# Moving weight folding, first fetches and first expert loads across stage barriers in a fused audio tower

### What does this kernel compute?

```python
# attention1 (x: layernorm of h)
q, k, v = x @ Wq.T, x @ Wk.T, x @ Wv.T
decay   = sigmoid(x @ Wd.T + bd)
scores  = (q @ k.T) * scale * exp(log(decay + 1e-8)[None, :] * clip(dist - 1, 0)) * (dist > 0)
h       = h + (scores @ v) @ Wo.T * out_scale
# ffn1 (x: layernorm of h), 32 experts, top 4, 256 places for each expert
w, idx  = top_k(softmax(x @ gate_w.T), 4);  w = w / w.sum()
buf[e, slot] = x[token]
y[e]    = (silu(buf[e] @ w_gate_up[e][:, :128]) * (buf[e] @ w_gate_up[e][:, 128:])) @ w_down[e]
h       = h + scatter_add(y * w) + shared_expert(x)
```

### Which lines change?

- The folding of attention1's weights (transposes, four products, copies) moves from the head of attention1 into ffn0's first block, behind the last batch's ranks on TensorE and behind the last turned copy on ScalarE; TensorE waits for it ahead of ffn0's tiles.
- The fetches of `ys` for batches 0 and 1 move from behind the barrier (and behind the clearing of the semaphores) to the end of ffn0's SyncE stream.
- The weights of ffn1's first four experts are loaded by SyncE at the start of attention1, and their rows of `xe` at its end, once all scatters have landed.
- In attention1's steps 0 and 1 VectorE takes batch 0's retention, second normalization, choice and placing ahead of the parts for later batches, TensorE forms batch 0's ranks sooner, and ScalarE its gate exponentials sooner.
- At the end the reads of `out` wait only for experts that add to `out`, and all are issued before the reads of `acc`.

```diff
@@ ffn0, first block, ScalarE (turn_out, then the part below; a later block: gelu table, padding stores, tiles)
             turn_out(1)
             with act.Fori(2, B) as b:
                 turn_out(b)
+            act.wait_ge(g.attention1_in, g.ATTENTION1_IN)
+            act.mul(g.nbd[:, :], g.nbd[:, :], -1.0).then_inc(g.turned_out, 1)
+            act.copy(g.wvo[:, :, D], g.wd[:, :])
+            act.wait_ge(g.turned, 1)
+            act.copy(g.woT[:, :, :], chunks(pF)).then_inc(g.turned_out, 1)
...
+            act.mul(g.wqk[:, :, :], chunks(pB[0]), D ** -0.5).then_inc(g.turned_out, 1)
+            act.wait_ge(g.turned, 4)
+            act.copy(g.wvo[:, :, 0:D], chunks(pF)).then_inc(g.turned_out, 1)
@@ ffn0, tiles, SyncE
             for r in range(RING):
                 sp.wait_ge(y_out[r], 16 * (TILES0 // RING))
+            fetch_rows(sp, g, ys, 0, 0)
+            fetch_rows(sp, g, ys, 1, 1)
@@ ffn0, tiles, TensorE
             pe.wait_ge(w_in, W_IN)
+            pe.wait_ge(g.turned_out, 5)
@@ attention1, SyncE
+            sp.dma_start(swg[:, :, :], ...).then_inc(sw_in, 16)
+            sp.dma_start(swd[:, :], ...).then_inc(sw_in, 16)
             for s in g.ffn1_sems.values():
                 sp.sem_clear(s)
-            fetch(0, 0)
-            fetch(1, 1)
-            sp.dma_start(swg[:, :, :], ...).then_inc(sw_in, 16)
-            sp.dma_start(swd[:, :], ...).then_inc(sw_in, 16)
+            for e in range(RING1):
+                load_weights1(sp, g, w, e, e, g.ffn1_sems[f"w_in{e}"])
...
             run_steps(sp, step)
+            for q in range(HELD_ROWS):
+                sp.wait_ge(scattered[q], 16 * 2 * K * (B // HELD_ROWS))
+            for e in range(RING1):
+                load_rows1(sp, g, xe, e, e, g.ffn1_sems[f"x_in{e}"])
@@ attention1, VectorE
+                if k == 0:
+                    weigh(s, k)
+                    shift_first(s, k)
+                    add_rows(s, k)
+                    add_retention(s, k)
+                    decay_gate(s, k)
+                    mask_weights(s, k)
+                    return
+                if k == 1:
+                    scale_second(s, k)
+                    weigh(s, k)
+                    shift_first(s, k)
+                    add_rows(s, k)
+                    add_retention(s, k)
+                    decay_gate(s, k)
+                    choose(s, k)
+                    place(At(2), 2)
+                    shared_product(s, k)
+                    mask_weights(s, k)
+                    return
@@ ffn1, SyncE
-            for e in range(RING):
-                load(e, e, True)
...
-            for r in range(RING):
-                sp.wait_ge(added[r], 16 * CT * E // RING)
...
+            for r in (0, 2):
+                sp.wait_ge(added[r], 16 * CT * E // RING)
             for c in range(CHUNKS):
-                sp.dma_start(wide(even, c), chunk(out, c)).then_inc(even_in[c % HELD], 16)
-                sp.dma_start(wide(odd, c), chunk(acc, c)).then_inc(odd_in[c % HELD], 16)
+                sp.dma_start(wide(even, c), chunk(out, c)).then_inc(even_in[c], 16)
+            for r in (1, 3):
+                sp.wait_ge(added[r], 16 * CT * E // RING)
+            for c in range(CHUNKS):
+                sp.dma_start(wide(odd, c), chunk(acc, c)).then_inc(odd_in[c], 16)
```

More of the change, by code:

```diff
@@ L37 @@
 I1 = 128
+RING1 = 4
 C_DCT, C_COS, C_SIN, C_ID = 0, 512, 512 + N, 512 + 2 * N
@@ L875, in _ @@
                 sp.dma_start(g.wd[:, :], w["L1_attn_Wd"].rearrange("a (c p) -> p (a c)", p=128)).then_inc(g.attention1_in, 16)
-            g.ATTENTION1_IN = 16 * (len(loads) + 1)
+            assert g.ATTENTION1_IN == 16 * (len(loads) + 1)
         @block.tensor
@@ L917, in _ @@
                     turn(b + 2, (b + 2) % SLOTS)
+            pe.wait_ge(g.attention1_in, g.ATTENTION1_IN)
+            for c in range(DC):
+                for r in range(DC):
+                    mm = pe.transpose(pF[:, D * c + 128 * r:D * c + 128 * r + 128],
+                                      g.wraw[:, 3, r, 128 * c:128 * c + 128], ident)
+            mm.then_inc(g.turned, 1)
+            for c in range(DC):
+                mm = pe.transpose(pR[:, E1 * c:E1 * c + E1], g.graw[:, 128 * c:128 * c + 128], ident[0:E1, 0:E1])
+            mm.then_inc(g.turned, 1)
+            for half in range(DC):
+                for c in range(DC):
+                    mm = pe.matmul(pB[0][:, D * half:D * half + D], g.wraw[:, 1, c, 128 * half:128 * half + 128],
+                                   g.wraw[:, 0, c, :], start=(c == 0), stop=(c == DC - 1))
+            mm.then_inc(g.turned, 1)
+            pe.wait_ge(g.turned_out, 2)
+            for half in range(DC):
+                for c in range(DC):
+                    mm = pe.matmul(pF[:, D * half:D * half + D], g.wraw[:, 2, c, 128 * half:128 * half + 128],
+                                   g.woT[:, c, :], start=(c == 0), stop=(c == DC - 1))
+            mm.then_inc(g.turned, 1)
         @block.scalar
@@ L1430, in step @@
                     sp.wait_ge(y_added, k + 4)
-                    fetch(k + 5, 1 - s.par)
+                    fetch_rows(sp, g, ys, k + 5, 1 - s.par)
                 if s.gone:
@@ L1438, in _, with ranks @@
             run_steps(sp, step)
+            for q in range(HELD_ROWS):
+                sp.wait_ge(scattered[q], 16 * 2 * K * (B // HELD_ROWS))
+            for e in range(RING1):
+                load_rows1(sp, g, xe, e, e, g.ffn1_sems[f"x_in{e}"])
         @block.tensor
         def _(pe):
[L1443 to L1464, removed]
+            def ranks(k):
+                pe.wait_ge(hots_set, k)
+                pe.matmul(psm[0:HT, 0:E], g.upb[:, :], hots[:, 0, :], start=True, stop=True)
+                pe.matmul(psm[0:HT, E:2 * E], g.upb[:, :], hots[:, 1, :], start=True, stop=False)
+                pe.matmul(psm[0:HT, E:2 * E], g.onesb[:, 0:HT], hots[:, 0, :], start=False, stop=True)
+                pe.matmul(psm[0:HT, 2 * E:3 * E], g.onesb[:, 0:HT], hots[:, 0, :], start=True, stop=False)
+                pe.matmul(psm[0:HT, 2 * E:3 * E], g.onesb[:, 0:HT], hots[:, 1, :], start=False, stop=True).then_inc(rank_full, 1)
             def turn(dst_full, src):
@@ L1519, in step @@
                     mm.then_inc(sgu_full, 1)
+                    if k == 1:
+                        ranks(k)
                 if s.next:
@@ L1535, in step @@
                 if s.past:
[L1536 to L1541, removed]
+                    if k != 1:
+                        ranks(k)
                     pe.wait_ge(sa_set, k)
@@ L1555, in _, with gate_exponentials @@
         def _(act):
-            def chunks(bank):
-                return bank[:, :].rearrange("p (c e) -> p c e", c=DC)
             act.preload_act_table_set("natural_log_exp_and_others")
[L1560 to L1570, removed]
             def halves(bank):
                 return bank[:, 0:2 * N].rearrange("p (c n) -> p c n", c=DC)
+            def gate_exponentials(k):
+                act.wait_ge(nmax_set, k)
+                for it in range(2):
+                    e = act.activation(e4[:, it, :], top[:, it, 0:K], ACT.Exp, bias=nmax[:, it:it + 1],
+                                       accum_out=esum[:, it:it + 1])
+                e.then_inc(e4_set, 1)
             def step(s):
@@ L1611, in step @@
                     act.copy(xT[:, :, :], halves(pT)).then_inc(t3_out, 1)
[L1612 to L1617, removed]
+                if s.past and k != 1:
+                    gate_exponentials(k)
             run_steps(act, step)
@@ L1652, in _, with weigh, place @@
                                       float(1 + HT * it + N * (q - HELD_ROWS)), None, ALU.add)
-            dve.wait_ge(loaded, g.ATTENTION1_IN)
+            def weigh(s, k):
+                dve.wait_ge(wgm_set, k + 1)
+                dve.wait_ge(s_full, k + 1)
+                dve.tensor_tensor(sc[:, :], psc[0:HT, 0:3 * HT], wgt[:, :], ALU.mult).then_inc(s_out, 1)
+            def place(s, k):
+                dve.wait_ge(rank_full, k - 1)
+                dve.wait_ge(run_set, k - 1)
+                dve.tensor_tensor(rank[:, :, :], psm[0:HT, 0:2 * E].rearrange("p (t e) -> p t e", t=2),
+                                  run[:, :].unsqueeze(1).broadcast_to([HT, 2, E]), ALU.add).then_inc(placing, 1)
+                dve.wait_ge(placing, 7 * k - 13)
+                dve.tensor_tensor(spread[:, :, :, :], hot[:, :, :].rearrange("p (t k) e -> p t k e", k=K),
+                                  rank[:, :, :].unsqueeze(2).broadcast_to([HT, 2, K, E]), ALU.mult).then_inc(placing, 1)
+                dve.tensor_tensor(run[:, :], psm[0:HT, 2 * E:3 * E], run[:, :], ALU.add).then_inc(run_set, 1)
+                dve.wait_ge(placing, 7 * k - 12)
+                dve.tensor_reduce(slot[:, :, :], spread[:, :, :, :], AX.X, ALU.add).then_inc(placing, 1)
+                dve.wait_ge(placing, 7 * k - 11)
```

(89 more changed lines are left out.)

131 lines of the change are left out of this document (56 added, 75 removed).

### Where does the old version spend its time?

The page is one execution under the profiler, slowest core; times in us unless marked ns, Lnnn a source line. Parts: engine busy times, 40 slices in busy tenths (PEclk is TensorE's granted clock), DMA queues, the critical chain, the costliest instruction groups (busy, mean ns, idle before and its releaser), DMA issues. The chain is left out here.

```text
span 1261.5 us, 25258 instructions
## 1 busy us (share of the span) xinstructions
PE 1024.7 (81%) x6866; PEld 814.9 (65%) x6867; DVE 793.8 (63%) x3430; ACT 637.3 (51%) x1857; POOL 893.2 (71%) x926
## 2 busy tenths in 40 slices
PE   6679999999999999998857499778888885487840
PEld 3457777777777777776656377657776773366630
DVE  4687777777777777776388544348888865144423
ACT  2277777777777777776611133335565552122210
POOL 0698889999988889989337445414777878388770
PEclk9799999999999999999965599989999996699985
DMA  5100111100111113000072333222443211499979
GB/s 176 34 21 17 52 52 51 50 26 25 50 51 50 51 50 108 0 1 1 2 230 66 101 99 105 70 62 68 119 117 91 52 24 28 113 239 238 243 111 397
DMA packets 90589, 108.50 MB, mean 86 GB/s; under 512 B 25680, under 2 KB 76424, under 8 KB 90396
## 3 DMA queue, kind: packets, MB, share of 16 engines
q1 hardware_dynamic: 58380, 81.70, 20.4%
q0 software_dynamic: 31568, 25.51, 10.0%
q10 hardware_dynamic: 576, 0.53, 0.1%
HBM read 59.21 MB, written 57.58 MB: 93 GB/s over the span
## 5 line engine op out<-in xcount | busy, mean ns | idle before, releaser
L514 ACT ACTIVATE pr<-sm,nmax 125x125 f32<-125x125 f32 (+1 forms) x512 | 224.6, 443 | 7.2 <-DVE nmax L660 7.2
L760 POOL TENSOR_TENSOR pr<-pr,rinv 125x250 f32<-125x250 f32 (+1 forms) x256 | 203.1, 814 | 16.8 <-DVE rinv L667 16.8
L748 POOL TENSOR_TENSOR rot<-rot,cst 128x500 f32<-128x500 f32 x128 | 149.3, 1166 | 53.1 <-DVE rot L678 51.1
L1759 POOL DMA_INDIRECT xe<-c_xr,c_rowi x128 | 155.3, 1213 | 40.6 <-issue 37.3
L660 DVE CUSTOM_DVE_ANT_0 sm<-Sp,cst 125x125 f32<-125x125 f32 (+1 forms) x512 | 150.0, 349 | 46.7 <-issue 46.7
L521 ACT COPY prT<-PT 125x750 f32<-125x750 f32 x128 | 100.7, 787 | 125.6 <-PE PT L375 125.5
L375 PEld LDWEIGHTS PT<-cst,pr 125*125 125x125 f32 x768 | 93.3, 188 | 47.6 <-issue 47.2
L375 PE MATMUL PT<-cst,pr 125*125 125x125 f32 x768 | 116.7, 288 | 5.5 <-POOL pr L760 5.4
L366 PE MATMUL Sp<-kT,qT 64*125 64x125 f32 (+1 forms) x1024 | 117.0, 347 | 0.2 <-DVE nmax L660 0.2
L404 PE MATMUL Pj<-wo,oT 128*125 128x256 f32 x768 | 101.6, 281 | 1.4 <-DVE oT L645 1.4
L404 PEld LDWEIGHTS Pj<-wo,oT 128*125 128x125 f32 x768 | 97.8, 186 | 5.6 <-DVE oT L645 1.6
(11 more groups left out here) (279 smaller groups left out, 2436.4 us busy)
## 6 DMA issues: line engine op xcount, KB each, us to landing
xe<-wraw SPq DMA_DIRECT2D x16, 530.0 KB, 5.1
d_x<-xe SPq DMA_DIRECT2D x32, 265.0 KB, 4.1
d_wgu<-in_L_ffn_w_gate_up_dram SPq DMA_DIRECT2D x32, 256.0 KB, 3.9
xin<-in_x_dram SPq DMA_DIRECT2D x16, 500.0 KB, 4.1
b_xg<-xs SPq DMA_DIRECT2D x39, 128.5 KB, 2.1
acc<-wraw SPq DMA_DIRECT2D x9, 512.0 KB, 6.0
b_w<-in_L_ffn_W_dram SPq DMA_DIRECT2D x16, 256.0 KB, 5.7
d_wdn<-in_L_ffn_w_down_dram SPq DMA_DIRECT2D x32, 128.0 KB, 4.2
```

What stands on the lines that cost most here:

```text
L514: e = act.activation(pr[:, t % 2, hd, c], sm[:, t % 2, hd, c], ACT.Exp, bias=nmax[:, t % 2, it, hd:hd + 1], scale=-1.0, accum_out=sums[:, ...
L748: pool.tensor_tensor(turned, turned, cst[:, C_SIN:C_SIN + N].unsqueeze(1).broadcast_to([128, 2, N]), ALU.mult).then_inc(rot_set, 1)
L760: e = pool.tensor_tensor(part, part, rinv[:, t % 2, :, it:it + 1].broadcast_to([HT, 2, HT * (it + 1)]), ALU.mult)
L1759: pool.indirect_dma_start(xe[:, :], bass.IndirectOffsetOnAxis(ap=rowi[:, q, it, c:c + 1], axis=0), xr[:, q, it, :], None, bounds_check=E * ...
```

### What were the times without the change?

| what | us |
|---|---|
| median of three executions | 1262.95 |
| the profiled execution | 1263.38, span 1261.5 |
| ranks of the last batch in ffn0's routing end on TensorE | 706.14 |
| first tile load of ffn0 | 718.27 |
| first instructions behind the barrier into attention1 | 821.25 |
| last scatter into xe issued, first instructions of ffn1 | 1079.82, 1085.41 |
| GpSimd starts on the first expert's rows | 1099.47 |
| first read of the final sum | 1228.47 |
| busy share of the span: PE, DVE, ACT, POOL | 81%, 63%, 51%, 71% |

### Did it help?

Run time went down by 0.74%.

The changed kernel took 1253.58 us (median of 5, 1250.62 to 1256.97) against 1262.95 us: the ratio is 0.9926, with a 95% interval of 0.9902 to 0.9950. The profiled execution, the slowest of the five, took 1256.97 us, with a span of 1255.1 us. Both profiled executions reach SyncE's first padding store at the same time (708.11 before, 708.08 after), so their later landmarks can be compared directly, and they differ by 6.4 us at the end, less than the 9.4 us of the medians.

What follows compares the result with a forecast made beforehand. Three stage hand-overs were taken as the limits, with GpSimd's scatters pacing the second attention and second FFN. Terms +4 - 6 - 2.5 + 1 - 1.5 - 3 = -8 us took 1262.95 to 1255 us, range 1248 to 1262.

Steps and rivals of the forecast that it cites:

- Fetches of batches 0 and 1 in front of the barrier: Second attention: first addition waits until 829.03 for a fetch behind barrier and clearing; fetching ahead gains some 6 us.
- Batch 0 ahead of later batches in the first two steps: Second attention: taking batch 0 first saves VectorE waits of about 2.5 us before the first scatter at 864.69.
- Eight weight loads ahead of batch 2's fetch: Second attention: eight weight loads now lie ahead of batch 2's fetch, giving 1 us back.
- a cold TensorE: Second attention's start: with batch 2's late fetch it takes back the gain; with padding costing 7 us, ends at 1266 us.
- The three terms above together: Second attention: 6 us and 2.5 us gained, 1 us given back; the start's gain reaches the stage's end.
- Folding moved into TensorE's idle time behind the routing: First FFN's routing: ScalarE's part delays its padding stores about 6 us, some made good; 4 us lost on the path.
- Early loads of the first experts: Second FFN: fewer bytes ahead of the first expert, barrier later by four row-load issues; 1.5 us gained at first yo.
- Earlier reads at the end: End of second FFN: reads start one expert's scatter sooner, about 4 us ahead of 1228.1; contention leaves 3 us gained.
- Contention: End of second FFN: reduces the gain from reads starting about 4 us sooner to 3 us.
- the pacing by GpSimd: Second attention from first scatter: GpSimd waited only 8.6 us for rows, so the start's gain reaches the stage's end.

### Why was the prediction right?

The time was forecast at 1255 us and measured at 1253.58 us, and faster was held the likelier side. The main cause of the gain is that the hand-overs between the stages became shorter, while the long stages behind them kept their length. In the two profiled executions the stretch from the barrier into the second attention to its first scatter fell from 43.4 to 39.8 us, the one from the barrier into the second FFN to the first expert's scatter from 14.1 to 10.1, and the one from the last scatter's issue to the end from 37.2 to 34.4. Against that stood two losses. Eight weight loads at the head of the second attention took 6.05 us back: with them moved away from there the stretch to the first scatter is 33.75 us, 9.7 less than before. And the first FFN lost 1.8 us to the folding.

- **Fetches of batches 0 and 1 in front of the barrier, forecast 6 us.** Right for the wait that it named: VectorE's first addition of fetched rows moved from 7.8 us behind the barrier to 0.8 us behind it, 7.0 us. The forecast had taken 6, for a longer issue ahead of the barrier; but the barrier was not made later by the two issues, which lie (819.12 to 819.91) within the 4.66 us for which GpSimd is idle ahead of it (822.56), before the change as after it. How much of it reached the first scatter depended on the next two terms. With the fetches alone put behind the barrier again, the first scatter came only 1.6 us later relative to the barrier, and the kernel took 1255.35 us; so as the change stands, most of these 7.0 us is lost again. In a kernel whose weight loads come later the stretch to the first scatter is 9.7 us shorter than before; 2.7 of that are the new order (next step), which leaves 7.0, and 2.1 of these hang on the folding being out of the way.
- **Batch 0 ahead of later batches in the first two steps, forecast 2.5 us.** Right: with the general order put back (in a kernel whose weight loads come later) the time from the barrier to the first scatter rose by 2.7 us, from 33.75 to 36.47.
- **Eight weight loads ahead of batch 2's fetch, forecast 1 us back.** This term was mis-sized most: it measured 6.05 us. With these loads moved to step 4 of the stage and nothing else changed, the time from the barrier to the first scatter fell from 39.80 to 33.75 us and the kernel from 1253.58 to 1243.86 us. The forecast counted a short delay of the fetch and missed two things. The fetch was issued 3.9 us later and arrived 1.45 us more slowly, so VectorE, which takes its work in order, waited 6.95 us in place of 1.61; 3.1 us of that reached the first scatter. And batch 0's masked scores stood behind that wait, so TensorE stood idle for 3.2 us and its granted clock, which had been at 1.00 (2.4 GHz), was back at 0.50 (1.2 GHz) for the next products, which took 3.0 us longer. The same eight products took 3.56 us behind the wait and 1.90 us without it. The forecast had named a cold TensorE only as a way to a slower kernel. The Trainium skill ("TensorE: Matmul & The Clock Gate", part 1) describes a default of 1.2 GHz that activity releases to 2.4 GHz; the trace agrees, with these two levels of the granted clock.
- **The three terms above together** were forecast to bring the first scatter 7.5 us nearer to the barrier, and it came 3.6 us nearer. So the forecast for this hand-over was half wrong, and the total hides it.
- **Folding moved into TensorE's idle time behind the routing, forecast 4 us lost.** Right in its mechanism, that ScalarE's part holds up ScalarE's padding stores, but too large in size: the first tile load came 1.8 us later relative to SyncE's first padding store (11.92 against 10.16 us), and was back at 9.98 us with the folding put back. ScalarE's four stores did start 5.57 us later, but took 3.54 us in place of 4.79 once SyncE's were no longer beside them. What the forecast left out is that the folding would have cost 2.1 us at the head of the second attention too, once the fetch is early (35.82 us from the barrier to the first scatter in place of 33.75, in kernels whose weight loads come later); so by the traces the move is worth about nothing, not a loss of 4.
- **Early loads of the first experts, forecast 1.5 us gained.** Right in direction, too small: the step that failed is that the barrier would be later by the issue of the row loads. It was not (4.41 us of idle time before it, as before), and the first expert's scatter came 10.1 us behind the barrier in place of 14.1. From the barrier to the issue of the last scatter, six kernels with these loads took 135.4 us on average (132.7 to 137.9) and two without 139.8, so 4.4 us; the changed kernel's own trace has 137.9, only 1.0 us less than before. Two kernels without weight loads at the head of the attention, timed together, are within 0.4 us of each other up to the first scatter; the one that loads the first experts early took 1243.86 us, the one that does not 1250.22 us.
- **Earlier reads at the end, forecast 3 us.** Right: with the old order of reads put back the stretch from the last scatter's issue to the end grew by 2.4 us, from 34.4 to 36.8, and the kernel took 1256.82 us. All six kernels with the early reads took 34.4 to 35.1 us for this stretch, both without them 36.8 and 37.2. Contention was there as forecast: the last scatter landed in 7.0 us under the reads and in 3.7 us without them. The Trainium skill ("DMA: Bandwidth & Descriptors", "Issuing engines are not separate DMA queues") says that transfers of all engines run on the same 16 DMA engines and interleave; the trace agrees with these two numbers.

The terms as measured, in different kernels: +1.8 - 7.0 - 2.7 + 6.05 - 4.4 - 2.4 = -8.65 us, beside -9.4 us by the medians (the interval of the ratio gives -12.4 to -6.3). That the sum came out at the forecast is in good part luck, a cancelling of errors: the cost of the weight loads was put 5 us too low, the loss by the folding 2.2 us too high and the gain by the experts' loads 2.9 us too low. What was right and carried the forecast is the pacing by GpSimd: the two stretches in which its scatters run almost without a break (219.0 to 221.9 us and 124.2 to 128.4 us in all eight kernels) hand what happens ahead of the first scatter on to the end, so only that, and the last phase, had to be summed.

What stays open: the stretch of the experts' scatters is 3.0 us longer in the changed kernel than before (127.8 against 124.9), and no run separates what the early start changes in it from the variation of 4.2 us among the kernels. The losses of the folding and of the old order are read from one trace each, on another chip than the kernel that they are held against; the medians of the two kernels, 1249.19 and 1250.38 us, are 5.3 and 6.5 us above its 1243.86 us, more than the traces' stretches explain.

### What carries over to other kernels?

When an engine with a fixed rate of issue (here GpSimd, with eight scatters for each batch) paces a stage, look at what stands between the barrier and its first issue; a microsecond saved there reaches the end, and one lost does as well. Loads fetched ahead for a later stage belong behind the small fetches that the running pipeline needs next, not at the head of the queue because there is room: here that order was worth 6 us at the first scatter and 9.7 us by the medians, about as much as the whole change. A wait in the first steps of a pipeline can cost more than its length, when it leaves TensorE idle and its clock falls back: here 3.0 us more. Work moved into an engine's idle time is free only if the other engines that help with it have nothing urgent queued behind their part.

### What did the runs show of the hardware that had not been expected?

- A barrier leaves room for issues. From the end of GpSimd's last indirect issue to the first instruction behind the barrier it was idle for 4.66 us (second attention) and 4.41 us (second FFN) in all eight profiled executions, with or without DMA issues of SyncE (0.79 and 1.94 us long) in that time.
- Clearing 44 semaphores on SyncE takes 3.0 us: in the changed kernel it lies between the end of the second load of the shared expert (823.47) and the first weight load (826.51).
- The same instructions reached the first padding store of the first FFN between 705.95 and 711.68 us in kernels that are alike up to there. For these two, which ran on different chips, the difference (455.39 against 461.20 us) is there already at the same input load in the first attention; among the four kernels timed on one chip it is 2.0 us (705.95 to 707.97). It moves whole times by as much as the terms judged here, which is why they are read relative to landmarks.
